# A triangular solve in 32 chains one slot apart, with four token blocks in four column groups of the array

**Profile.** One profiled execution on the slowest core, in us unless ns is written; L12 is line 12 of the kernel. 1 busy time (PEld: TensorE's weight loads), 2 busy tenths in 40 slices (PEclk: granted clock), 3 DMA queues, 4 the chain that ended last, 5 costly groups with the idle time before them and its releaser, 6 DMA issues. The chain is left out here.

```text
span 1635.5 us, 29435 instructions
## 1 busy us (share of the span) xinstructions
PE 959.4 (59%) x9380; PEld 749.7 (46%) x9381; DVE 857.8 (52%) x3040; ACT 476.5 (29%) x1486; POOL 539.9 (33%) x596
## 2 busy tenths in 40 slices
PE   0399656747793699993290523336513699996221
PEld 0266545624682588882160422225511377774110
DVE  3765435345399333335544266356579566774232
ACT  0222323423382222222030021121200378884000
POOL 4222204233361000000266203520000477774774
PEclk9988767969597555555595555657655799998555
DMA  5000001110300200004231121273014244453122
GB/s 174 0 0 0 0 26 42 44 35 21 86 4 1 65 12 15 12 8 120 79 103 48 42 65 32 65 246 133 28 37 79 58 129 133 134 132 85 51 53 60
DMA packets 131254, 100.61 MB, mean 62 GB/s; under 512 B 32576, under 2 KB 117440, under 8 KB 130880
## 3 DMA queue, kind: packets, MB, share of 16 engines
q1 hardware_dynamic: 115008, 66.08, 14.5%
q0 software_dynamic: 16128, 32.99, 7.9%
HBM read 72.82 MB, written 26.21 MB: 61 GB/s over the span
## 5 line engine op out<-in xcount | busy, mean ns | idle before, releaser
L1110 POOL DMA_INDIRECT L_ffn_c_og<-L_ffn_o_dram,L_ffn_dest x160 | 154.5, 966 | 112.6 <-PEq L1101 48.9
L2706 POOL DMA_INDIRECT L_ffn_x_xg<-L_ffn_xn_dram,L_ffn_who x160 | 153.0, 957 | 99.7 <-POOLq L2538 51.2
L774 POOL IOTA L_ffn_sort_iota_e<- 128x8 f32 (+1 forms) x3 | 0.4, 144 | 362.1 <-POOLq L1879 265.4
L2729 PE MATMUL L_ffn_x_p_h<-L_ffn_wgu,L_ffn_x_xgt 128*128 x320 | 100.8, 438 | 0.0
L2833 DVE SCALAR_TENSOR_TENSOR L_ffn_x_hid<-L_ffn_x_sg,L_ffn_x_gate,L_ffn_x_p_h 128x128 f32<-128x128 f32 x160 | 55.6, 348 | 53.5 <-ACT L_ffn_x_sg L2786 52.2
L1141 DVE TENSOR_TENSOR h<-h,L_ffn_c_og 128x128 f32 x96 | 28.1, 293 | 83.4 <-DMA L_ffn_c_og<-L_ffn_o_dram,L_ffn_dest 83.4
L997 POOL DMA_INDIRECT L_ffn_x_xg<-L_ffn_xn_dram,L_ffn_who x48 | 46.2, 963 | 58.8 <-POOLq L993 36.4
L1673 DVE TENSOR_TENSOR a1s_rr<-a1s_p_c,a_kv 32x128 f32<-32x128 f32 x96 | 27.0, 290 | 72.2 <-PE a1s_p_c L1767 67.6
L1726 ACT ACTIVATE a1s_uu<-a1s_p_c 32x128 f32<-32x128 f32 x128 | 32.7, 266 | 103.6 <-PE a1s_p_c L1784 103.3
L2729 PEld LDWEIGHTS L_ffn_x_p_h<-L_ffn_wgu,L_ffn_x_xgt 128*128 128x128 f32 x320 | 55.1, 192 | 13.2 <-issue 0.4
L2781 ACT ACTIVATE L_ffn_x_xgt<-L_ffn_x_p_t 128x128 f32<-128x128 f32 x160 | 32.1, 290 | 95.5 <-PE L_ffn_x_p_t L2722 95.4
(11 more groups left out here) (530 smaller groups left out, 2715.7 us busy)
## 6 DMA issues: line engine op xcount, KB each, us to landing
L_ffn_o_dram<-L_ffn_x_ob SPq DMA_DIRECT2D x104, 128.0 KB, 1.8
L_ffn_wgu<-in_L_ffn_Wg SPq DMA_DIRECT2D x1, 5120.0 KB, 18.4
L_ffn_wgu<-in_L_ffn_Wu SPq DMA_DIRECT2D x1, 5120.0 KB, 32.4
L_ffn_xn_dram<-L_ffn_xn SPq DMA_DIRECT2D x4, 1024.0 KB, 6.1
L_ffn_wd<-in_L_ffn_Wd SPq DMA_DIRECT2D x4, 1024.0 KB
L_ffn_x_xg<-L_ffn_xn_dram,L_ffn_who POOLq DMA_INDIRECT x248, 2.6
L_ffn_w2a<-in_L_ffn_W SPq DMA_DIRECT2D x5, 512.0 KB, 10.0
L_ffn_c_og<-L_ffn_o_dram,L_ffn_dest POOLq DMA_INDIRECT x160, 2.5
```

What stands on the lines that cost most here:

```text
L1110: g.indirect_dma_start(out=og[:, u, r, :], out_offset=None, in_=o_dram, in_offset=bass.IndirectOffsetOnAxis(ap=dest_c[:, n:n + 1], axis=0) ...
L2706: g.indirect_dma_start(out=xg[:, t % DEEP, u, :], out_offset=None, in_=xn_dram, in_offset=bass.IndirectOffsetOnAxis(ap=route.who[:, U * t ...
L2729: nc.tensor.matmul(p_h[u][:, 0:2 * H], xgt[:, t % 2, u, :], wgu[:, expert(pe, experts, t, u)].rearrange("c e n -> c (e n)"), start=True, s ...
```

**Timings so far.**

| what | value |
|---|---|
| time, median of 3 runs | 1632.86 us (1632.36 to 1634.3) |
| the profiled execution's own time | 1637.33 us |
| its span in the profile | 1635.5 us |
| TensorE matmul busy over the span | 959.4 us (59%) |
| VectorE / ScalarE / GpSimd busy | 857.8 / 476.5 / 539.9 us |
| mean granted TensorE clock | 0.699 |
| the stage's solve products (L1784), all of them | 49.8 + 16.9 us busy |
| the stage's products with earlier blocks (L1767) | 50.5 us busy |
| VectorE's right sides (L1673) | 27.0 us busy, 96 instructions |
| ScalarE's copies of solved blocks (L1726) | 32.7 us busy, 128 instructions |

**Computes.**

```python
def step(S, inp):
    q_t, k_t, v_t, w_t, beta_t, g_t = inp
    Sw = jnp.einsum('bhdm,bhm->bhd', S, w_t)
    S = S - beta_t[:, :, None, None] * jnp.einsum('bhd,bhm->bhdm', Sw, w_t)
    S = S + jnp.einsum('bhd,bhm->bhdm', k_t, v_t)
    q_g = q_t.reshape(B, HKV, G, D) * scale
    res = jnp.einsum('bhgd,bhdm->bhgm', q_g, S)
    res = res * jnp.exp(g_t.reshape(B, HKV, G))[..., None]
    return (S, res.reshape(B, H, D))
_, out = jax.lax.scan(step, S0, (qs, ks_, vs, ws, bs, gs))
out = jnp.moveaxis(out, 0, 1).reshape(B, T, H * D)
return out @ Wo.T
```

**Modification.** The unit of work becomes a chain, one half of a sequence (4 heads): 32 chains, n = 2b + r. Chain n's block c is handled in slot n + 2c, so that one slot holds up to four blocks of four chains, block 0 of chain i, block 1 of chain i - 2, block 2 of chain i - 4 and block 3 of chain i - 6. There are 38 such slots, and 4 more for the outputs behind them. `earlier(i)` and `solve(i)` go through the heads and, inside each head, through the blocks: neighbouring products write different groups of 32 columns of the array. All of them contract over 128 rows. For that the inverses lie in a block diagonal tile that is zero elsewhere (four loads per slot, a ring of four slots), GpSimd sets L to zero wherever its source token is not in an earlier block, and the solved blocks lie in buffers of eight chains that start at zero. The right sides of a slot come from four sequences' kv; 16 copies by DMA place them in a skewed tile `sk`, so that one 128x128 addition makes all right sides of a slot (before: one of 32x128 for each block but the first). The tiles are cleared at the start of the stage. ScalarE makes up to four copies of 32x128 per slot.

The added lines, cut:

```diff
     NH, DH, PER, CK = 8, 32, 4, 32
     NC = T // CK
     EARLY = T - CK
+    CHAINS = 2 * B
+    SLOTS_ = CHAINS + 2 * (NC - 1)
+    RING, LIVE, PART = 4, 8, 4
     with Space(nc) as s:
+        lo = s.sb("a1s_lo", [T, LIVE, PER, T])
+        uu = s.sb("a1s_uu", [T, LIVE, PER * DH])
+        xs = s.sb("a1s_xs", [T, RING, PER, T])
+        sk = s.sb("a1s_sk", [T, B + NC - 1, 2, PER * DH])
+        rr = s.sb("a1s_rr", [T, PER * DH])
...
         p_c = s.ps("a1s_p_c", [T, 2, 4, T])
...
         def block_of(c):
             return slice(CK * c, CK * c + CK)
+        def blocks(i):
+            return [c for c in range(NC) if 0 <= i - 2 * c < CHAINS]
+        def loads_through(i):
+            return sum(len(blocks(k)) for k in range(i % RING, i + 1, RING))
         with nc.Block() as block:
             @block.sync
             def _(sp):
...
+                def skewed(part):
+                    for c in range(NC):
+                        sp.dma_start(sk[block_of(c), PART * part + c:PART * part + c + PART],
+                                     kv[block_of(c), PART * part:PART * part + PART, 0].rearrange(
+                                         "p b (r n) -> p b r n", r=2)).then_inc(sk_in[part], 16)
+                def inverses(i):
+                    for c in blocks(i):
+                        first = PER * (i - 2 * c)
+                        sp.dma_start(xs[block_of(c), i % RING, :, block_of(c)],
+                                     inv_dram[first:first + PER, block_of(c)].rearrange("p t c -> t p c")
+                                     ).then_inc(x_in[i % RING], 16)
+                sp.wait_ge(xs_zero, 1)
+                for i in range(RING):
+                    inverses(i)
+                sp.wait_ge(edges, 1)
+                for part in range(B // PART):
+                    skewed(part)
+                for i in range(RING, SLOTS_):
+                    sp.wait_ge(x_ps, i - RING + 1)
+                    inverses(i)
+            @block.gpsimd
+            def _(g):
+                g.memset(sk[:, 0:NC - 1], 0.0)
+                g.memset(sk[:, B:B + NC - 1], 0.0).then_inc(edges, 1)
+                g.memset(lo[:, 0:2], 0.0)
+                g.memset(lo[:, 2:LIVE], 0.0).then_inc(lo_zero, 1)
+                for n in range(CHAINS):
+                    g.wait_ge(l_copied, n + 1)
+                    rows = lo[0:EARLY, n % LIVE, :, CK:T]
+                    g.affine_select(out=rows, in_=rows, compare_op=ALU.is_gt, fill=0.0, base=CK,
+                                    pattern=[[0, PER], [CK, NC - 1], [0, CK]], channel_multiplier=-1).then_inc(l_ready, 1)
             @block.vector
             def _(v):
...
+                def right_sides(i):
+                    if i < 2:
+                        part = 0
+                        v.wait_ge(sk_in[0], 16 * NC)
+                        if i:
+                            v.wait_ge(x_ps, i)
+                    else:
+                        v.wait_ge(e_ps, i - 1)
+                        part = min(i // 2, B - 1) // PART
+                        if i // 2 < B and i // 2 % PART == 0 and i % 2 == 0:
+                            v.wait_ge(sk_in[part], 16 * NC)
+                    nc.vector.tensor_tensor(rr[:], p_c[:, i % 2, 0], sk[:, i // 2, i % 2], ALU.add).then_inc(rr_ready, 1)
...
+                def outputs(n):
+                    b, r = n // 2, n % 2
+                    v.wait_ge(v_ps, n + 1)
+                    nc.vector.tensor_tensor(ot[:, r], p_o[:, r], kv[:, b, 1, r * T:(r + 1) * T], ALU.add).then_inc(ot_ready, 1)
+                def mask(n):
+                    v.wait_ge(c_ps, n + 1)
+                    nc.vector.tensor_tensor(cm[:, :, n % 2], p_s[:, :, (2 + n % 2) * T:(3 + n % 2) * T],
+                                            per_tile(K.up_to[:], PER), ALU.mult).then_inc(cm_ready, 1)
+                nc.vector.memset(xs[:], 0.0).then_inc(xs_zero, 1)
+                nc.vector.memset(p_c[:, :, 0], 0.0)
+                nc.vector.memset(uu[:], 0.0).then_inc(uu_zero, 1)
+                v.wait_ge(uu_zero, 1)
+                for i in range(CHAINS + 10):
+                    if i < SLOTS_:
+                        right_sides(i)
+                    if i >= 11 and i % 2:
+                        finish((i - 11) // 2)
+                    if 0 <= i - 9 < CHAINS:
+                        outputs(i - 9)
+                    if 0 <= i - 8 < CHAINS:
+                        mask(i - 8)
+                    if i >= 11 and i % 2:
+                        b = (i - 11) // 2
+                        v.wait_ge(h_done, b + 1)
+                        nc.vector.bn_stats(K.stats[:, b, :], K.h[:, b, :])
             @block.scalar
             def _(act):
+                def turned(n):
+                    act.wait_ge(ut_ps, n + 1)
+                    nc.scalar.activation(ut[:, n % 2], p_o[:, 2 + n % 2], ACT.Copy, scale=-1.0).then_inc(ut_ready, 1)
                 def low(n):
                     act.wait_ge(l_ps, n + 1)
...
+                    nc.scalar.activation(lo[0:EARLY, n % LIVE, :, CK:T], p_s[0:EARLY, :, n % 2 * T + CK:(n % 2 + 1) * T],
+                                         ACT.Copy, scale=-1.0).then_inc(l_copied, 1)
+                def solved(i):
+                    act.wait_ge(x_ps, i + 1)
+                    for c in reversed(blocks(i)):
+                        last = nc.scalar.activation(uu[block_of(c), (i - 2 * c) % LIVE], p_c[block_of(c), i % 2, 1],
+                                                    ACT.Copy)
+                    last.then_inc(uu_ready, 1)
+                act.wait_ge(lo_zero, 1)
+                act.wait_ge(uu_zero, 1)
+                for i in range(CHAINS + 7):
+                    if i < CHAINS:
+                        low(i)
+                    if 0 <= i - 7:
+                        turned(i - 7)
+                    if i < SLOTS_:
+                        solved(i)
             @block.tensor
             def _(pe):
...
+                def earlier(i):
+                    pe.wait_ge(uu_ready, i - 1)
+                    if i - 2 < CHAINS:
+                        pe.wait_ge(l_ready, i - 1)
+                    pe.nop(nofuse=True)
+                    for j in range(PER):
+                        for c in blocks(i):
+                            if c:
+                                n = (i - 2 * c) % LIVE
+                                last = nc.tensor.matmul(p_c[block_of(c), i % 2, 0, DH * j:DH * j + DH],
+                                                        lo[:, n, j, block_of(c)], uu[:, n, DH * j:DH * j + DH],
+                                                        start=True, stop=True)
+                    last.then_inc(e_ps, 1)
+                def solve(i):
+                    pe.wait_ge(x_in[i % RING], 16 * loads_through(i))
+                    pe.wait_ge(rr_ready, i + 1)
+                    if i >= 2:
+                        pe.wait_ge(uu_ready, i - 1)
+                    pe.nop(nofuse=True)
+                    for j in range(PER):
+                        for c in blocks(i):
+                            last = nc.tensor.matmul(p_c[block_of(c), i % 2, 1, DH * j:DH * j + DH],
+                                                    xs[:, i % RING, j, block_of(c)], rr[:, DH * j:DH * j + DH],
+                                                    start=True, stop=True)
+                    last.then_inc(x_ps, 1)
+                def turn(n):
+                    pe.wait_ge(uu_ready, n + 7)
                     if n >= 2:
...
+                        pe.wait_ge(ot_ready, n - 1)
+                    nc.tensor.transpose(p_o[:, 2 + n % 2], uu[:, n % LIVE], K.ident[:]).then_inc(ut_ps, 1)
...
+                def low(n):
+                    b, r = n // 2, n % 2
+                    if n:
+                        pe.wait_ge(l_copied, n)
+                    if n >= 9:
+                        pe.wait_ge(cm_ready, n - 8)
+                    pe.nop(nofuse=True)
+                    for j in range(PER):
+                        d = slice(DH * j, DH * j + DH)
+                        last = nc.tensor.matmul(p_s[0:EARLY, j, r * T + CK:(r + 1) * T], wt[d, b, r, 0:EARLY],
+                                                wt[d, b, 2 + r, CK:T], start=True, stop=True)
+                    last.then_inc(l_ps, 1)
+                def values(n):
+                    b, r = n // 2, n % 2
+                    pe.wait_ge(cm_ready, n + 1)
+                    if n + 1 < CHAINS:
+                        pe.wait_ge(ut_ready, n + 2)
+                    pe.nop(nofuse=True)
+                    for j in range(PER):
+                        h = slice(DH * (PER * r + j), DH * (PER * r + j) + DH)
+                        last = nc.tensor.matmul(p_o[DH * j:DH * j + DH, r], wq[:, b, 0, h], cm[:, j, r], start=True,
+                                                stop=True)
+                    last.then_inc(v_ps, 1)
+                def queries(n):
+                    b, r = n // 2, n % 2
```

(93 more changed lines are left out.)

**Forecast.** TensorE was taken to bound the solving stage: 81 us of full slots, 52 us of filling and draining and 8 us of start make 141 us in place of 196, 55 us less, so 1578 us, range 1560 to 1606.

**Outcome.** New time over old: 0.957, so faster.

| | before | after |
|---|---|---|
| time, median (lowest to highest) | 1632.61 us (1629.73 to 1634.3) | 1560.86 us (1557.84 to 1570.76) |
| ratio after / before, 95% interval | | 0.957 (0.954 to 0.960) |
| span of the profiled execution | 1635.5 us | 1560.4 us |
| matmul busy | 959.4 us | 860.4 us |
| GpSimd busy | 539.9 us | 564.0 us |

The account below looks back on a forecast made before the run.

Parts of the forecast that it names:

- The direction and the mechanism for the products: Solving stage: small products spread over column groups take 20 ns a record against 66 ns; chance of a faster kernel 0.94.
- A full slot at the old clock: Solving stage, one slot of the new order: 2.25 + 1.4 + 0.2 us, 3.85 us against 5.95.
- changes of group: Small products of a full slot: two group changes add 0.3 us to 1.1 us of records.
- the other work: Low, queries, values, turn and project on TensorE: unchanged, 2.25 us per chain.
- the wait for ScalarE's copy: Full slot: the queries now wait for ScalarE's copy of the low block, 0.2 us added.
- the clock would stay at 0.50: Solving stage: TensorE's granted clock was given as 0.50 before the change; no term for a different clock.
- the 21 full slots: Solving stage: 21 slots at 3.85 us each take 81 us.
- The last slots: End of the solving stage: ten draining slots at about 2.8 us each.
- the filling: Early part of the solving stage: eleven filling slots at about 2.2 us each.
- the start: Ahead of the first solve: clearing the buffers and the skewed loads take an estimated 8 us.
- the likeliest time: Whole kernel: 1578 us, 55 us less, with the solving stage at 141 us in place of 196.
- The way to a slower kernel that was named: 128-row weights in different column groups do not overlap: 66 ns a record, about 15 us added, 1648 us; chance slower 0.04.

**Why the prediction was right.**

**The direction and the mechanism for the products held.** The prediction said that TensorE bounds the stage and that spreading the small products over column groups makes them quick: 20 ns a record in place of 66 ns. In the stretch where the changed kernel ran at the old clock, 1.2 GHz, the 56 small records of a slot (the unit of the new order of work: one block each of up to four half sequences; a product stands in the trace as two records) took 0.40 + 0.61 = 1.01 us, 18 ns each.

**A full slot at the old clock was about right, by two errors that cancel.** It put 3.85 us, against 5.95 us for half a sequence before. From the trace about 4.0 us follow (an estimate, 3.46 us for a slot without the projection plus half of a projection's 1.15 us). The small products were cheaper than the 1.4 us it gave them with their changes of group, the other work and the wait for ScalarE's copy dearer.

**The step that failed is that the clock would stay at 0.50.** It never said so in a term of its own, but all its durations were taken at that clock. The granted clock rose to 1.00 at about 581 us and stayed there almost to the end of the stage, and the 21 full slots took 65.4 us (579.55 to 644.94 us) in place of 81. The last slots took 20.7 us in place of 28. Against that, the filling took 27.7 us in place of 24, because the inverses of one slot waited behind 16 copies in the queue (4.1 us), and the start 10.0 us in place of 8. The sum is 123.8 us where 141 were forecast, which is the 17 us by which the kernel ended under the likeliest time. That the time still fell inside the range, 0.9 us above its lower end, is luck: nothing in the sum allowed for the clock.

**The main cause of the measured outcome is that the small products contract over 128 rows in place of 32 to 96.** With the products cut back to their own rows, and the new order of work kept, the kernel took 1632.5 us with the heads of one block one after another, the time of the kernel before (1631.2 us beside it, ratio 1.0009, 0.9996 to 1.0022), and 1650.9 us with neighbouring products in different column groups; the clock stood at 0.50 in both. The chains one slot apart, the skewed right sides and the wider additions brought nothing without the rows.

The 128 rows do two things, and neither is the small part:

- They let the clock rise. With only the solve products of the kernel before made 128 rows long, and its order of work kept, it took 1589.5 us, 41.7 us less. At 1.2 GHz such a product was as slow as the short one (1.06 us for 16 records); the clock, 0.78 to 1.00 in most of the stage, made the difference. The products followed each other in one column group as before, so overlap has no part in these 41.7 us.
- They let products in different column groups overlap where the blocks would otherwise have different numbers of rows. At the same 1.2 GHz, rotating through the blocks, a record of the products with earlier blocks came every 25 ns over 128 rows and every 120 ns over 32, 64 and 96 in turn. The solve products, with 32 rows throughout, overlapped without it (32 records in 0.58 us, against 0.40 us over 128 rows).

How the clock and the overlap share the gain, per half sequence:

| | 1.2 GHz | 2.4 GHz |
|---|---|---|
| old order, products of one block one after another | 5.95 us | 4.1 us (solves over 128 rows) |
| new order, rotating over 128 rows | about 4.0 us (an estimate, as above) | 3.07 us |

Each by itself takes off about 1.9 us, and the second of them only about 1 us more. The gain of 72 us has two causes of about the same size, and which one counts for more depends on which is counted first. The lower row differs from the upper one by the order of work too; what that is worth beside the overlap was not separated. By the same figures, the changed kernel at 1.2 GHz throughout would have had a stage of about 150 us and taken about 1587 us (an estimate, 21 full slots at 4.0 in place of 3.1 us, and the last ten longer by a third). No kernel was made that rotates over 128 rows and stays at 1.2 GHz, so this part was not measured.

Exchanging the loops of the changed kernel, so that all heads of one block come before the next block, does not settle it: it took 1566.0 us, 68 us less than the kernel before, timed beside it (1634.2 us), at a clock of 1.00, but its 56 records still came 23 ns apart, against 12 ns with rotation and 39 ns for products of one block alone at this clock. More than half of the overlap was left. A slot took 3.44 us in place of 3.07 us, while the clock rose later with rotation (about 581 us against about 566 us); by the medians 5 us were left of that, and the two ratios' intervals overlap (0.957, 0.954 to 0.960; 0.958, 0.956 to 0.961).

The clock in the rows: before the change TensorE had a product in flight for 48.8 of 50 us and stood at 1.2 GHz for 195 us; after it, for 12.5 of 15 us, and stood at 2.4 GHz. The Trainium skill, "TensorE: Matmul & The Clock Gate", section Part 1: The HAM clock gate (the "warmup" mystery), says that the throttled 1.2 GHz is the default and that activity lifts it to 2.4 GHz. The trace agrees on the two levels, and on dense work as what lifts it: 128x128 products added ahead of the stage raised the clock before the first solve. The busy share of the profile does not tell which level is granted: it was the higher in the kernel that stayed at 1.2 GHz.

The way to a slower kernel that was named, no overlap at all and 66 ns a record, did not come: the products over 128 rows in different column groups did overlap.

**What to carry to other kernels.**

Before summing durations of TensorE, look at the granted clock of the stretch and ask whether the change alters the rows over which the products contract; the stage here was busy all the time with products over 32 to 96 rows and stood at half the clock. Filling the contraction with zeros up to 128 rows cost nothing per product here and doubled the clock, so it is worth trying before an order of work is redesigned. Do not interleave products of different row counts. Loads that a later slot needs are better put ahead of bulk copies in the same queue; this follows from the 4.1 us of waiting here and was not tried.

**What the runs showed of the hardware.**

- With TensorE busy for 97.6% of a stretch its clock stood at 0.50. Entered at 1.00, after added 128x128 products, the same stage (busy for 3.5 and 3.8 of 4 us) was back at 0.50 within 4 us of its first solve.
- A wait of 3 us for a load, in the filling slots, came together with the fall of a clock that added dense products had raised (1.00 in 556 to 560 us, 0.50 in 564 to 568 us).
- At 1.2 GHz, products of 32 columns that follow each other in one column group took 66 ns a record (1.06 us for 16) over 32 rows and as much over 128; at 2.4 GHz it was 39 ns (0.63 us for 16). Through four column groups, with 128 rows, it was 12.5 ns (0.40 us for 32) at 1.2 GHz and 8 ns (0.25 us for 32) at 2.4 GHz; alternating between 32, 64 and 96 rows, about 120 ns at 1.2 GHz.
